# Two feed-forward layers: one plain fp32 product in place of three fp32r products

### Which function is being tuned?

```python
def _L0_ffn_ref(input, SU_ug, SU_dp, Wscale_ug, Wscale_dp, W_up, W_gate, W_down):   # INTER = 1024, SCALE = 64
    x = fwht(x * SU_ug) / SCALE
    x_up = x @ W_up.T * (Wscale_ug[:INTER] * SCALE)
    x_gate = x @ W_gate.T * (Wscale_ug[INTER:] * SCALE)
    x = jax.nn.silu(x_gate) * x_up
    x = fwht(x * SU_dp) / SCALE
    x = x @ W_down.T * (Wscale_dp * SCALE)
    return x.reshape(input.shape)
...
x = x + _L0_attn_a_ref(_layernorm(x), ...)
x = x + _L0_ffn_ref(_layernorm(x), ...)
x = x + _L0_attn_b_ref(_layernorm(x), ...)
x = x + _L0_ffn_ref(_layernorm(x), ...)
x = x + _L1_attn_a_ref(_layernorm(x), ...)
x = x + _L1_ffn_ref(_layernorm(x), ...)
x = x + _L1_attn_b_ref(_layernorm(x), ...)
x = x + _L1_ffn_ref(_layernorm(x), ...)
```

### Which lines change?

Only `mlp_layer` changes. The weights, features and middle stay plain fp32, each product is one fp32 matmul, and the copies and subtractions that split operands go away, with GpSimd's whole part. The statistics of a chunk's four tiles, with their square root, are taken during the chunk ahead of it (at its slices 1 and 2, normalized after slice 3). `h_tok` and `hT` get two buffers. The loops over chunks are unrolled.

```diff
@@ -795,9 +795,6 @@
 def mlp_layer(nc, name, x_res, consts, w_ug, w_dn):
     ident = consts["ident"]
     CT = 4
     NC = NT // CT
@@ -805,16 +802,13 @@
     KI = INTER // P
     with ExitStack() as ctx:
         sb, pb, sem, start = allocators(nc, ctx, name)
-        stats = sb("stats", [P, NT, 6], F32)
-        mv = sb("mv", [P, NT, 2], F32)
-        rstd = sb("rstd", [P, 3, NT], F32)
-        h_tok = sb("h_tok", [P, CT, D], F32)
-        hT = [sb(f"hT_{part}", [P, KD, CW], F32R) for part in ("hi", "lo")]
-        ug = [sb(f"ug_{part}", [P, KD, 2 * INTER], F32R) for part in ("hi", "lo")]
-        dn = [sb(f"dn_{part}", [P, KI, D], F32R) for part in ("hi", "lo")]
+        stats = sb("stats", [P, 2, CT, 6], F32)
+        mv = sb("mv", [P, 2, CT, 2], F32)
+        rstd = sb("rstd", [P, 2, 3, CT], F32)
+        h_tok = sb("h_tok", [P, 2, CT, D], F32)
+        hT = sb("hT", [P, 2, KD, CW], F32)
         gated = sb("gated", [P, 2, CW], F32)
-        whole = sb("whole", [P, 2, CW], F32)
-        mid = [sb(f"mid_{part}", [P, KI, CW], F32R) for part in ("hi", "lo")]
+        mid = sb("mid", [P, KI, CW], F32)
         ps_t = [pb(f"ps_t{i}", [P, 512], F32) for i in range(2)]
         ps_g = [pb(f"ps_g{i}", [P, 512], F32) for i in range(2)]
         ps_u = [pb(f"ps_u{i}", [P, 512], F32) for i in range(2)]
@@ -823,147 +817,124 @@
         var_ready, std_ready = sem("var_ready"), sem("std_ready")
         h_ready, hT_psum, hT_ready = sem("h_ready"), sem("hT_psum"), sem("hT_ready")
         gu_psum, silu_ready, mid_ready = sem("gu_psum"), sem("silu_ready"), sem("mid_ready")
-        w_hi, w_lo = sem("w_hi"), sem("w_lo")
-        lo_ready, mid_hi, mid_lo = sem("lo_ready"), sem("mid_hi"), sem("mid_lo")
         y_psum, x_done = sem("y_psum"), sem("x_done")
         block = start()
-        PIECES = [(w_ug[:, k, c:c + 512], ug[0][:, k, c:c + 512], ug[1][:, k, c:c + 512]) for c in range(0, 2 * INTER, 512) for k in range(KD)] + \
-                 [(w_dn[:, j:j + 2, :], dn[0][:, j:j + 2, :], dn[1][:, j:j + 2, :]) for j in range(0, KI, 2)]
         @block.tensor
         def _(pe):
             def to_features(c):
                 for r in range(2):
                     pe.wait_ge(h_ready, START + 2 * c + r + 1)
+                    if c >= 1:
+                        pe.wait_ge(hT_ready, START + 2 * (c - 1) + r + 1)
                     for k in range(KD):
                         for tl in range(2):
                             mm = nc.tensor.transpose(ps_t[r][:, 256 * k + 128 * tl:256 * k + 128 * tl + 128],
-                                                     h_tok[:, 2 * r + tl, 128 * k:128 * k + 128], ident[:])
+                                                     h_tok[:, c % 2, 2 * r + tl, 128 * k:128 * k + 128], ident[:])
                     mm.then_inc(hT_psum, 1)
-            def chunk(c, last):
-                pe.wait_ge(lo_ready, START + 2 * c + 2)
+            def gate_and_up(c, j):
+                if j == 0:
+                    pe.wait_ge(hT_ready, START + 2 * c + 2)
+                n = KI * c + j
+                if n >= 2:
+                    pe.wait_ge(mid_ready, START + n - 1)
+                for at, ps in ((0, ps_u), (INTER, ps_g)):
+                    for k in range(KD):
+                        mm = nc.tensor.matmul(ps[j % 2][:], w_ug[:, k, at + P * j:at + P * j + P], hT[:, c % 2, k, :],
+                                              start=(k == 0), stop=(k == KD - 1))
+                mm.then_inc(gu_psum, 1)
+            def down(c, t):
+                if t % 2 == 0 and c >= 1:
+                    pe.wait_ge(x_done, START + 2 * (c - 1) + t // 2 + 1)
                 for j in range(KI):
-                    if j >= 2:
-                        pe.wait_ge(mid_ready, START + KI * c + j - 1)
-                    for base, ps in ((0, ps_u), (INTER, ps_g)):
-                        for k in range(KD):
-                            mm = three(nc, ps[j % 2][:], [w[:, k, base + P * j:base + P * j + P] for w in ug], [h[:, k, :] for h in hT],
-                                       k == 0, k == KD - 1)
-                    mm.then_inc(gu_psum, 1)
-                if not last:
+                    if t == 0:
+                        pe.wait_ge(mid_ready, START + KI * c + j + 1)
+                    mm = nc.tensor.matmul(ps_y[t // 2][:, D * (t % 2):D * (t % 2) + D], mid[:, j, P * t:P * t + P], w_dn[:, j, :],
+                                          start=(j == 0), stop=(j == KI - 1))
+                if t % 2 == 1:
+                    mm.then_inc(y_psum, 1)
+            to_features(0)
+            for c in range(NC):
+                for j in range(KI):
+                    gate_and_up(c, j)
+                if c + 1 < NC:
                     to_features(c + 1)
                 for t in range(CT):
-                    if t == 0:
-                        pe.wait_ge(x_done, START + 2 * c)
-                    for j in range(KI):
-                        if t == 0:
-                            pe.wait_ge(mid_lo, START + KI * c + j + 1)
-                        mm = three(nc, ps_y[t // 2][:, D * (t % 2):D * (t % 2) + D], [m[:, j, P * t:P * t + P] for m in mid],
-                                   [w[:, j, :] for w in dn], j == 0, j == KI - 1)
-                    if t % 2 == 1:
-                        mm.then_inc(y_psum, 1)
-            to_features(0)
-            pe.wait_ge(w_lo, START + len(PIECES))
-            with pe.Fori(0, NC - 1) as c:
-                chunk(c, False)
-            chunk(NC - 1, True)
-        @block.gpsimd
-        def _(pool):
-            for n, (w, hi, lo) in enumerate(PIECES):
-                pool.wait_ge(w_hi, START + n + 1)
-                nc.gpsimd.tensor_tensor(lo, w, hi.bitcast(F32), ALU.subtract).then_inc(w_lo, 1)
-            with pool.Fori(0, NC) as c:
-                for j in range(KI):
-                    pool.wait_ge(mid_hi, START + KI * c + j + 1)
-                    if j == 0:
-                        pool.wait_ge(y_psum, START + 2 * c)
-                    nc.gpsimd.tensor_tensor(mid[1][:, j, :], whole[:, j % 2, :], mid[0][:, j, :].bitcast(F32), ALU.subtract)\
-                      .then_inc(mid_lo, 1)
+                    down(c, t)
         @block.scalar
         def _(act):
+            def root(c):
+                act.wait_ge(var_ready, START + c + 1)
+                nc.scalar.activation(rstd[:, c % 2, 1], rstd[:, c % 2, 0], ACT.Sqrt).then_inc(std_ready, 1)
             def to_features(c):
                 for r in range(2):
                     act.wait_ge(hT_psum, START + 2 * c + r + 1)
-                    if r == 0:
-                        act.wait_ge(gu_psum, START + KI * c)
-                    nc.scalar.copy(hT[0][:, :, 256 * r:256 * r + 256],
-                                   ps_t[r][:].rearrange("p (k n) -> p k n", k=KD)).then_inc(hT_ready, 1)
-            def middle_hi(c, j):
-                act.wait_ge(mid_ready, START + KI * c + j + 1)
-                if j == 0:
-                    act.wait_ge(y_psum, START + 2 * c)
-                nc.scalar.copy(mid[0][:, j, :], whole[:, j % 2, :]).then_inc(mid_hi, 1)
-            def chunk(c, last):
+                    if c >= 2 and r == 0:
+                        act.wait_ge(gu_psum, START + KI * (c - 1))
+                    nc.scalar.copy(hT[:, c % 2, :, 256 * r:256 * r + 256], ps_t[r][:].rearrange("p (k n) -> p k n", k=KD)).then_inc(hT_ready, 1)
+            root(0)
+            to_features(0)
+            for c in range(NC):
                 for j in range(KI):
-                    act.wait_ge(gu_psum, START + KI * c + j + 1)
-                    if j >= 2:
-                        act.wait_ge(mid_ready, START + KI * c + j - 1)
-                    else:
-                        act.wait_ge(mid_ready, START + KI * c)
+                    n = KI * c + j
+                    act.wait_ge(gu_psum, START + n + 1)
+                    if n >= 2:
+                        act.wait_ge(mid_ready, START + n - 1)
                     nc.scalar.activation(gated[:, j % 2, :], ps_g[j % 2][:], ACT.Silu).then_inc(silu_ready, 1)
-                    if j >= 1:
-                        middle_hi(c, j - 1)
-                middle_hi(c, KI - 1)
-                if not last:
+                    if j == 2 and c + 1 < NC:
+                        root(c + 1)
+                if c + 1 < NC:
                     to_features(c + 1)
-            for w, hi, lo in PIECES:
-                nc.scalar.copy(hi, w).then_inc(w_hi, 1)
-            act.wait_ge(var_ready, START + 1)
-            nc.scalar.activation(rstd[:, 1], rstd[:, 0], ACT.Sqrt).then_inc(std_ready, 1)
-            to_features(0)
-            with act.Fori(0, NC - 1) as c:
-                chunk(c, False)
-            chunk(NC - 1, True)
         @block.vector
         def _(v):
-            layer_norm_statistics(nc, v, x_res, stats, mv, rstd, dve, var_ready, std_ready)
+            step = Steps(v, dve)
+            step.begin(0)
+            def statistics(c):
```

(48 more changed lines are left out.)

### What does the profiler show before the change?

The page is one execution under the profiler, slowest core; times in us unless marked ns, Lnnn a source line. Parts: engine busy times, 40 slices in busy tenths (PEclk is TensorE's granted clock), DMA queues, the critical chain, the costliest instruction groups (busy, mean ns, idle before and its releaser), DMA issues. The chain is left out here.

```text
span 4295.1 us, 60933 instructions
## 1 busy us (share of the span) xinstructions
PE 3294.5 (77%) x20044; PEld 2111.1 (49%) x20044; DVE 2321.7 (54%) x5418; ACT 1619.3 (38%) x3324; POOL 1339.3 (31%) x1543
## 2 busy tenths in 40 slices
PE   5889889789879999979978998984551677774452
PEld 2344445468734444548843444544451555554352
DVE  3666667232266676732247666757323666667421
ACT  1454546333235555643325555551111322221110
POOL 5324241032312222132222122123673221124573
PEclk8899999999979999989988999995775598995676
DMA  4222131100033223100033232213675000003576
GB/s 125 53 53 56 39 71 31 44 0 0 10 74 75 51 55 75 31 1 0 0 69 64 42 75 56 50 44 107 155 164 131 0 1 0 0 1 135 128 164 178
DMA packets 249284, 258.64 MB, mean 60 GB/s; under 512 B 34768, under 2 KB 224336, under 8 KB 248656
## 3 DMA queue, kind: packets, MB, share of 16 engines
q1 hardware_dynamic: 223024, 215.45, 20.0%
q0 software_dynamic: 24576, 37.77, 5.1%
q10 hardware_dynamic: 1440, 2.36, 0.4%
HBM read 167.44 MB, written 86.84 MB: 59 GB/s over the span
## 5 line engine op out<-in xcount | busy, mean ns | idle before, releaser
L681 DVE TENSOR_REDUCE attn_m<-attn_ps_a 128x1 f32<-128x512 f32 (+3 forms) x1920 | 1110.0, 629 | 348.0 <-PE attn_ps_a L523 205.4
L611 ACT ACTIVATE attn_probs<-attn_ps_s 128x512 f32<-128x512 f32 (+2 forms) x1920 | 941.5, 562 | 404.3 <-PE attn_ps_s L455 324.7
L455 PE MATMUL attn_ps_s<-attn_qs,attn_ks 99*128 99x512 bf16 (+3 forms) x2304 | 696.9, 333 | 127.8 <-ACT attn_probs L611 68.9
L523 PE MATMUL attn_ps_a<-attn_ks,attn_qs 96*128 96x512 bf16 (+3 forms) x2304 | 728.7, 338 | 20.6 <-DVE attn_m L681 13.0
L414 POOL TENSOR_SCALAR_AFFINE_SELECT attn_probs<-attn_probs 128x512 f32<-128x512 f32 x384 | 247.3, 649 | 1062.4 <-ACT attn_probs L611 1058.8
L473 PE MATMUL attn_ps_o<-attn_probs,attn_v_aug 128*32 128x512 f32 (+3 forms) x4608 | 457.2, 516 | 4.4 <-POOL attn_probs L414 4.4
L455 PEld LDWEIGHTS attn_ps_s<-attn_qs,attn_ks 99*128 99x128 bf16 x2304 | 209.5, 98 | 482.3 <-ACT attn_probs L611 187.8
L526 PE MATMUL attn_ps_a<-causal_q,ident_b 128*128 128x128 bf16 x1536 | 316.4, 225 | 0.0
L523 PEld LDWEIGHTS attn_ps_a<-attn_ks,attn_qs 96*128 96x128 bf16 x2304 | 227.8, 99 | 149.6 <-DVE attn_m L681 55.1
L884 POOL TENSOR_TENSOR mlp_mid_lo<-mlp_whole,mlp_mid_hi 128x512 fp32r<-128x512 f32 x128 | 164.1, 1287 | 393.4 <-ACT mlp_mid_hi L901 393.4
L473 PEld LDWEIGHTS attn_ps_o<-attn_probs,attn_v_aug 128*32 128x32 f32 x4608 | 123.5, 112 | 246.5 <-issue 199.7
(11 more groups left out here) (284 smaller groups left out, 6373.2 us busy)
## 6 DMA issues: line engine op xcount, KB each, us to landing
stacks<-attn_cq SPq DMA_DIRECT2D x96, 384.0 KB, 2.4
attn_qs<-stacks SPq DMA_DIRECT2D x576, 64.0 KB, 3.7
attn_ks<-stacks SPq DMA_DIRECT2D x270, 128.0 KB, 4.1
moe1e_w_gu<-in_gate_up SPq DMA_DIRECT2D x64, 192.0 KB, 3.3
moe2e_w_gu<-in_gate_up SPq DMA_DIRECT2D x64, 192.0 KB, 3.4
moe_rows<-moe_rows SPq DMA_DIRECT2D x16, 640.0 KB, 4.5
moe_sums<-moe_zeros SPq DMA_DIRECT2D x2, 4224.0 KB, 17.9
moe_sums<-x_res SPq DMA_DIRECT2D x2, 4096.0 KB, 14.2
```

Source lines behind the costliest of these rows:

```text
L455: mm = nc.tensor.matmul(bank[:, w * i:w * i + w], ks[r][0:KALL, h, 128 * kt:128 * kt + 128], qs[r][0:KALL, c, h, q0 - 512 * c:q0 - 512 * c ...
L523: mm = nc.tensor.matmul(bank[:, w * i:w * i + w], qs[r][0:KSUM, qt // 4, h, 128 * (qt % 4):128 * (qt % 4) + 128], ks[r][0:KSUM, h, k0:k0 + w],
L611: nc.scalar.activation(to, of, ACT.Exp, scale=DH ** -0.5).then_inc(p_ready, 1)
L681: nc.vector.tensor_reduce(to, of, AX.X, ALU.max, negate=False).then_inc(mine(u), 1)
```

### How long did it take before?

| | |
|---|---|
| time, median of 3 runs | 4292.84 us (4292.46 to 4302.13) |
| the profiled execution's own time | 4296.88 us |
| its span in the trace | 4295.1 us |
| mean granted TensorE clock | 0.875 |
| TensorE busy (PE) | 3294.5 us, 77% |
| VectorE busy (DVE) | 2321.7 us, 54% |
| ScalarE busy (ACT) | 1619.3 us, 38% |
| GpSimd busy (POOL) | 1339.3 us, 31% |

### What happened to the run time?

Change in run time: +1.9%.

| | before | after |
|---|---|---|
| time, median | 4292.65 us (4292.16 to 4302.13) | 4375.66 us (4370.72 to 4380.61) |
| ratio of after to before | | 1.0188, 95% interval 1.0167 to 1.0209 |
| the profiled execution: its time, its span | 4296.88, 4295.1 us | 4380.61, 4378.9 us |
| mean granted clock | 0.875 | 0.879 |
| busy: PE, DVE | 3294.5, 2321.7 us | 3415.0, 2305.0 us |

The kernel became 83.0 us slower, where +105 was forecast (range 4376 to 4420). TensorE, the engine that bounds, was busy for 120 us more; what the change took off the other three engines gave back less than that.

What follows compares the result with a forecast made beforehand. The prediction took TensorE as the bound where the change acts: +8.2 us a chunk, +131 us for 16 chunks, less 26 us at two layer starts, gives +105 us, 4398 us, range 4376 to 4420.

Steps and rivals of the forecast that it cites:

- -13 us for each: Start of each feed-forward layer: 19 us before the first product become an estimated 6 us, -26 us for two layers.
- the chunk's +8.2 us: Each 512-token feed-forward chunk: plain fp32 products add 6.0 us in gate and up, about 2.2 us in down.
- splitting within a chunk was off the path: Inside each feed-forward chunk: splitting operands was taken not to hold up the kernel, so removing it got no term.
- a merged row of another layer: Attention-layer records: fourteen of 512 columns take 6.25 us, about 0.435 us each; two records make a 0.87 us product.
- the forecast of 2.2: Down projection of a chunk: 32 products of 256 columns, 0.43 us each against an estimated 0.37, about +2.2 us.
- new waits and a lower clock: TensorE: new waits, or a lower clock, may move the kernel's time by 10 to 20 us.

### Why was the prediction right in its direction and wrong in its size?

**The main cause, as forecast.** The feed-forward layers are bound by TensorE, and one plain fp32 product costs more of it than three fp32r products. In the new order of work, with nothing else different, the kernel took 4256.84 us with three fp32r products (their low parts left out) and 4375.66 us with plain fp32: +118.8 us, in chunks of 34.68 against 42.15 us; in the traces the two layers show 117.8 us of it. A plain product of 512 columns takes 0.86 us (two records of 0.43), three fp32r products 0.68 to 0.70. "One in place of three" is a count of lines of code; on the engine a plain product takes nearly four times one fp32r product. The Trainium skill, FP8 and Floating Point Precision, section TensorE Precision Notes, gives true fp32 as four passes through the array. The traces come near four if one fp32r product is one such pass, which the page does not say: 0.86 / 0.227 = 3.8.

**The rest of the change gives time back, about a third of that.** With three products kept in the new order (no splitting, statistics a chunk ahead), the kernel is 0.9906 of the kernel before, interval 0.9890 to 0.9923; the two layers are 35 us shorter in the traces (the other 5 us by which the traces differ lie behind the second layer, where the code is the same). Of this 26 us is the layer's start, 19.00 to 5.94 us, twice; the prediction had -13 us for each, from an estimate, and it was -13.06. Its reasons were the late statistics and the missing low part of the features; that the splitting of the weights held the start too, it did not say. Some 10 us is the chunk, 35.29 to 34.68 us, sixteen times; the prediction had nothing for it.

**The step that failed: the chunk's +8.2 us, which was +6.86.** Sixteen times the difference is 21.4 us, and the time missed the forecast of 4398 by 22.3. By parts of the chunk:

| us in one chunk | before | after | difference | forecast |
|---|---|---|---|---|
| gate and up | 22.23 | 27.47 | +5.24 | +6.0 |
| transposes | 0.79 | 0.87 | +0.08 | 0 |
| down | 12.27 | 13.81 | +1.54 | +2.2 |
| sum | 35.29 | 42.15 | +6.86 | +8.2 |

Most of the miss is on the side of before. The prediction priced the old chunk by the distance between its products alone, 32 x 0.68 = 21.8 us for gate and up and 32 x 0.37 = 11.8 us for down, and said without a reason that splitting within a chunk was off the path. The old chunk took 22.23 and 12.27 us, for TensorE waited in it twice. In gate and up the third slice's weights waited 0.56 us for VectorE's multiplication, behind a table load on ScalarE, and products start 0.53 us apart there in place of 0.23. In down the last low part from GpSimd came late, and products start 0.70 us apart in place of 0.12. Busy time hid part of this (49.30 of 50 us), since a record of 0.39 us outlasts the 0.23 us to the next product.

After the change no wait is left. The wait on GpSimd went with the low parts: with three products and no splitting, down took 11.47 us. The wait behind the table load went with the loop: it stood in the seven looped chunks of the old layer and not in the eighth, which is written out with all splitting, and there gate and up took 21.78 us; and where the old kernel's loops were written out with the splitting kept, the middle chunks have no load ahead of their first Silu either. The longer product was not needed for either: with three products and no splitting a slice of the chunk lasts 2.80 us (2.72 before, 3.43 with plain products), ScalarE loads two tables in each chunk, and TensorE does not wait. Whether the longer product would have covered the two waits by itself, no run shows.

The rest is the price of the plain product: 0.87 us was worked out from a merged row of another layer, and a steady chunk shows 0.86; that is 0.4 us in gate and up. In down it is some 0.2 us: the forecast of 2.2 goes with 0.44 us a product, where a steady chunk shows 0.43, and with the 0.43 that the prediction names its own terms give 1.9.

**Neither part would have told the whole.** Putting the statistics of all tiles back at the start of the changed kernel's layers cost 25.8 us: the first product came 17.14 us after the first statistics, not 5.94. Yet the statistics a chunk ahead alone, put into the kernel before, gave nothing (1.0007, interval 0.9997 to 1.0016): the start still took 15.91 us, with the weights being split and the normalization slowed beside GpSimd (5.18 us for four tiles), and in each chunk the slowed normalization (3.13 us where it takes 1.38 with GpSimd idle) made TensorE wait 0.83 us, so that a chunk took 36.18 us in place of 35.29. The gain of 13 us at a layer's start needs both parts: no splitting, and late statistics.

**What the range missed.** The range began at 4376, within the spread of the runs (4370.72 to 4380.61). Its width was argued from new waits and a lower clock, which can only add time, and neither came: TensorE was busy for 50.00 of 50 us at a granted clock of 1.00. Waits that the old kernel had and the new one would not, which take time off, were not weighed.

### What carries over to other kernels?

Price a product in engine time, not in lines: find the distance between starts of the same kind of product in a steady stretch, count its records against the code, and multiply. Then measure the stage that the change replaces from start to end and compare it with its products' sum: what is over is mostly waits, and each of them is asked whether it outlives the change. And where two things hold the start of a layer, moving one earlier gives only the distance to the other; work moved on VectorE is priced beside what GpSimd does at that time.

### What did the runs show that was not expected?

VectorE's normalization of one tile (a tensor_scalar of 128x256, operands in SBUF) took a median of 0.41 us with GpSimd idle. Where the statistics are taken a chunk ahead and the splitting is kept, many of the tiles fall beside GpSimd's subtractions of about 1.3 us, and the median is 1.18 us (0.40 to 1.38): the same instruction, moved to another moment, cost about three times as much. The rows of all 64 tiles, with splitting and without (shortest/median/longest in ns):

```profile
L949 DVE TENSOR_SCALAR mlp_h_tok<-x_res,mlp_mv,mlp_rstd x64: 400/1183/1379, 875.3 to 2128.1; 128x256 f32<-128x256 f32 x64
L918 DVE TENSOR_SCALAR mlp_h_tok<-x_res,mlp_mv,mlp_rstd x64: 404/408/414, 869.7 to 2089.2; 128x256 f32<-128x256 f32 x64
```

Four tiles took 5.18 us at the start of the layer and 3.13 us in a chunk, against 1.38 us with GpSimd idle. The Trainium skill, SBUF — State Buffer, section Terms, says that VectorE and GpSimd arbitrate for a port pair that is held for a full instruction, so that the loser blocks and does not share. The traces agree: 5.18 / 4 = 1.3 us a tile is about the length of one of GpSimd's subtractions beside it (four in 5.08 us). Which of VectorE's modes was used, no run here shows.
